# Reordering the blocks of a pass on TensorE in a windowed-attention and feed-forward kernel

## The chip, the cores and the metric

One Trainium2 chip, of which the program uses one core. The metric is the device time of one execution in microseconds; lower is better. Inputs and outputs lie in the chip's memory.

## The reference

The input x is 2 x 2048 x 256 in f32. One layer of attention and one feed-forward layer are computed, each with a layernorm before it and one behind it, whose result is added to x:

```python
x = x + layernorm(attention(layernorm(x)))
x = x + layernorm(ffn(layernorm(x)))
```

The attention has 16 heads of 64. Scores outside a band of 64 positions to each side are not left out but are zero, so they still count in the softmax:

```python
Q, K, V = x @ Wq + bq, x @ Wk + bk, x @ Wv + bv      # 256 -> 1024, 16 heads
columns = where(abs(j - i) <= 64, Q @ K.T, 0.0)
out = softmax(columns) @ V;  return out @ Wo + bo     # 1024 -> 256
```

The feed-forward part (silu(gate) * up, then down, hidden size 768, weights as integers over 127) comes after the attention and is not touched by the change.

## The kernel before

**Tiling.** The 4096 tokens are cut into 16 chunks of 256 (two tiles of 128). The 16 heads are taken as 8 pairs. A pair k = 8 c + p means head pair p of chunk c, so there are 128 of them; two pairs are a macro, 64 in all, and four macros are a chunk. Each matmul on f32 data of the projections, scores and output projection is made of three products of a high and a low part (THREE), to keep the accuracy; every product of the projections therefore stands twice, in a hi and a lo form, and each result in PSUM is read by ScalarE (rounded to the high part, hi_done) and then by VectorE (the rest, lo_done).

**The work of a pass.** TensorE's program is written out by hand: setup, then the function macro (L805) for m_ = 0 to 62 (L871), then a tail that ends the attention while the feed-forward weights are prepared (L874 to L902). I call one call of macro a pass. It works at several stages of the pipeline at once: it projects queries and keys for the next macro (project_qk, L597, pairs 2m+2 and 2m+3, which I call A and B), computes the scores of the current one (scores, L667), and handles the macro two behind (LAG = 2): it transposes its softmax weights (transpose_weights, L656, pairs A and B) and multiplies them by the values (weights_times_values, L687). It also projects one piece of values (project_v, L618), and by the position j in the chunk it transposes x (j = 0 and 3, L646), transposes the sums r (j = 2, L704), or begins with the output projection of the chunk before (j = 3, L717). In the first passes small pieces of setup stand between (sum_values, turn_sums, make_g).

The order of a pass before is: output projection where there is one, transposes A, projection A, transposes B, projection B, transposes of x or r, values, scores (both pairs), weights times values (both pairs).

**The other engines' lists** are also written by hand, and run in order; they meet through semaphores.
- VectorE (macro, L1191): masks of both pairs of the macro before (mask, L1111: four masked copies out of the scores' banks with a maximum each, and neg_m), at j = 3 normalise_x and the normalisers; then second_weights_out of pair A of two behind (L1128, the copy of the transposed weights out of PSUM, signal pt_b), values_out (L1103, the copy of the value piece that TensorE projected in the pass before, signal v_done), output_lo (L1135), qk_lo of pair A (L1075), normalisers A, second_weights_out of pair B, normalisers B, x_lo or rt_low, qk_lo of pair B.
- ScalarE (macro, L966): exponentials of pair A of the macro before, output_hi, qk_hi A, first_weights_out A (signal pt_a), two exponentials of pair B, first_weights_out B, two more exponentials, x_hi or rt_out, qk_hi B.
- GpSimd (macro, L1353): scale_weights of both pairs of the macro before (L1326), at j = 3 y_power, at j = 0 the residual (L1347), which adds y to x_res.

**PSUM.** There are eight banks. Two, ps_proj, are shared by all projections in turn: the item at place n of the written order of projections (ORDER, built at L91: in each pass A, B, values) uses bank n % 2, so before an item is computed, the item two places earlier must have been emptied:

```python
n = ORDER.index(item) - 2                     # wait_bank, L592
pe.wait_ge(*((lo_done, qk_count(old[1])) if old[0] == "qk" else (v_done, v_count(*old[1:]))))
```

For projection A the item two earlier is projection B of the pass before, for projection B it is the value piece of the pass before, for the values it is projection A of the same pass. Four banks, ps_st, hold the scores of a pair and later its transposed weights: two for each parity of k. Transposes of pair k wait for its weights from GpSimd and for the mask of pair k + 2, the last user of the same two banks (L658, L659):

```python
pe.wait_ge(weights_done, k + 1)
pe.wait_ge(masked, 4 * min(k + 3, 2 * MACROS))
```

The scores of pair k wait for both copies of the transposed weights of pair k - 4 (pt_a, pt_b), and so do weights times values of pair k for its own (L690, L691). One bank, ps_o (named ps_row in the trace, like ps_misc), takes the product of weights and values, and ps_misc everything small and the output projection.

Of the kernel before, what the change touches and what calls it, by code (L numbers as in the profile page):

```python
# [88 lines left out]
def swapped(t):  # L89

    return t % KEY_SLOTS == KEY_SLOTS - 1  # L91
# [12 lines left out]
def value_piece(m):  # L104

    c, j = divmod(m, PER_CHUNK)
    block, half = 2 * c + 2 + j % 2, j // 2
    return (block, half) if block <= TILES else None
# [346 lines left out]
def attention(nc, dram, x_res, ident, half_neg, w, keep, ffn):  # L455
    ctx = ExitStack()
    with ctx:
# [91 lines left out]
        def item_bank(item):  # L549
            return ps_proj[ORDER.index(item) % 2]  # L550

        def qk_count(k):

            return len(FIRST_KEYS) + k + 1

        def v_count(block, half):

            return sum(x[0] == "v" for x in ORDER[:item_count(("v", block, half))])
# [5 lines left out]
        def xnt_count(c, half):  # L564

            return KE * c + half + 1

        def in_range(macro):
            return 0 <= macro < MACROS

        def pairs_of(macro):
            return 2 * macro, 2 * macro + 1

        def key_window(tensor, p, t):

            if swapped(t):
                return tensor[:, p, :].rearrange("r (t c) -> r t c", t=KEY_SLOTS)[:, 0:KEY_SLOTS:2, :]
            at = t % KEY_SLOTS * P
            return tensor[:, p, at:at + WIN]

        def as_window(cols, t):

            return cols.rearrange("r (t c) -> r t c", t=2) if swapped(t) else cols
# [5 lines left out]
        def _(pe):  # L589
            def wait_bank(item):  # L590

                n = ORDER.index(item) - 2  # L592
                if n >= len(FIRST_KEYS) + len(FIRST_VALUES):
                    old = ORDER[n]
                    pe.wait_ge(*((lo_done, qk_count(old[1])) if old[0] == "qk" else (v_done, v_count(*old[1:]))))

            def project_qk(k):  # L597

                c, p = divmod(k, PAIRS)
                dst = item_bank(("qk", k))  # L600
                wait_bank(("qk", k))
                pe.wait_ge(xnt_lo, xnt_count(c, 1))
                for n, (a, b) in enumerate(THREE):
                    for kx in range(KE):
                        nc.tensor.matmul(dst[:, 0:CHUNK], w["q", a][:, kx, p * P:(p + 1) * P], xnt[b][:, c % 2, kx, 0:CHUNK],  # L605
                                         start=(n + kx == 0), stop=(n == 2 and kx == KE - 1))
                turned = swapped(2 * c + 1)
                for n, (a, b) in enumerate(THREE):
                    for kx in range(KE):
                        moving, to = xnt[b][:, c % 2, kx, HALF:XW], dst[:, CHUNK:2 * CHUNK]  # L610
                        if turned:
                            moving = moving.rearrange("r (t c) -> r t c", t=2)[:, ::-1, :]
                            to = to.rearrange("r (t c) -> r t c", t=2)
                        last = nc.tensor.matmul(to, w["k", a][:, kx, p * P:(p + 1) * P], moving,  # L614
                                                start=(n + kx == 0), stop=(n == 2 and kx == KE - 1))
                last.then_inc(proj_mm, 1)
# [50 lines left out]
            def scores(k):  # L667

                pe.wait_ge(lo_done, qk_count(k))
                c, p = divmod(k, PAIRS)  # L670
                if k >= 2 * LAG:
                    pe.wait_ge(pt_a, k - 2 * LAG + 1)
                    pe.wait_ge(pt_b, k - 2 * LAG + 1)
                elif k >= 2:
                    pe.wait_ge(masked, 4 * (k - 2) + 4)
                for tile in range(2):
                    t = 2 * c + tile
                    for n, (a, b) in enumerate(THREE):
                        for h in range(2):
                            rows = slice(h * HEAD_DIM, (h + 1) * HEAD_DIM)  # L680
                            last = nc.tensor.matmul(as_window(ps_st[k % 2][h][:, tile * WIN:(tile + 1) * WIN], t),  # L681
                                                    q[a][rows, k % SLOTS, tile * P:(tile + 1) * P],
                                                    key_window(key[b][rows, :, :], p, t),
                                                    start=(n == 0), stop=(n == 2))
                last.then_inc(scores_mm, 1)

            def weights_times_values(k):  # L687

                c, p = divmod(k, PAIRS)
                pe.wait_ge(pt_a, k + 1)  # L690
                pe.wait_ge(pt_b, k + 1)  # L691
                pe.wait_ge(v_done, v_count(2 * c + 2, p // PER_CHUNK))
                if k >= 2:
                    pe.wait_ge(ot_lo, k // 2)
                t, out_at = 2 * c, k % 2 * CHUNK
                for j, at, width, to in ((t + 1, 0, 2 * P, 0), (t, 2 * P, P, 0), (t + 2, 3 * P, P, P)):
                    for h in range(2):
                        col = (2 * p + h) * HEAD_DIM
                        last = nc.tensor.matmul(ps_o[h * HEAD_DIM:(h + 1) * HEAD_DIM, out_at + to:out_at + to + width],  # L699
                                                v[:, j % 4, col:col + HEAD_DIM], pt[:, k % 2, h, at:at + width],  # L700
                                                start=(j == t + 1), stop=(j == t + 2), skip_group_check=True)
                last.then_inc(pv_mm, 1)
# [83 lines left out]
            def turn_sums(half):  # L786
                pe.wait_ge(vsum_out, half + 1)
                for p in range(PAIRS // 2):
                    last = nc.tensor.transpose(ps_misc[:, p * BATCH:(p + 1) * BATCH], vsum_row[:, p * P:(p + 1) * P],
                                               ident[0:BATCH, 0:BATCH])  # L790
                last.then_inc(vsum_t, 1)

            def make_g():
                pe.wait_ge(diag_lo, 1)
                for b_ in range(BATCH):
                    dst = ps_misc[0:GROWS, b_ * E:(b_ + 1) * E]
                    for p in range(PAIRS):
                        at = (b_ * PAIRS + p) * GROWS
                        for n, (a, b) in enumerate(THREE):
                            nc.tensor.matmul(dst, diag_part[a][:, at:at + GROWS], w["o", b][:, p, :],  # L800
                                             start=(p + n == 0), stop=False)
                    last = nc.tensor.matmul(dst, last_row, bo_row, start=False, stop=True)
                last.then_inc(g_mm, 1)

            def macro(m_):  # L805
                c, j = divmod(m_, PER_CHUNK)
                behind = m_ - LAG
                if j == 3 and c >= 1:
                    output_projection(c - 1)
                if m_ in (1, 2):  # L810
                    sum_values(m_ - 1)
                if m_ == 3:
                    make_g()
                if in_range(behind):
                    transpose_weights(2 * behind)
                if in_range(m_ + 1):
                    project_qk(2 * m_ + 2)
                if m_ == 0:
                    transpose_x(1, 0)
                if m_ in (1, 2):  # L820
                    turn_sums(m_ - 1)
                if in_range(behind):
                    transpose_weights(2 * behind + 1)
                if in_range(m_ + 1):
                    project_qk(2 * m_ + 3)
                if j == 0 and c + 1 < CHUNKS:
                    transpose_x(c + 1, 1)
                if j == 2 and c >= 1:
                    transpose_r(c - 1)
                if j == 3 and c + 2 < CHUNKS:  # L830
                    transpose_x(c + 2, 0)
                if value_piece(m_):
                    project_v(*value_piece(m_))
                if m_ == 0:
                    turn_rows()
                for k in pairs_of(m_):
                    scores(k)
                if in_range(behind):
                    for k in pairs_of(behind):
                        weights_times_values(k)  # L840

            def turn_weights(*groups):
                for at in groups:
# [27 lines left out]
            for m_ in range(MACROS - 1):  # L871
                macro(m_)
# [871 lines left out]
```

## Time and profile before

| what | value |
|---|---|
| runs shown | 963.1 and 963.22 us, median 963.16 us |
| profiled execution | 963.33 us |
| its span, first to last instruction | 961.5 us |
| granted TensorE clock, mean | 0.992 |

The profile is of one execution. The span is what the profiler saw between the first and the last instruction; the execution's own time has 1.8 us more around it. The granted clock is the share of TensorE's full clock that it was given; 1.00 is 2.4 GHz and 0.50 is 1.2 GHz. In the timelines the columns are start, length (both in us), engine, line, operation, what is written and read, count, and in brackets the idle time of the engine just before, with what ended it. Ends of matmuls are modelled, so that a matmul's recorded length reaches over the start of the next one. MATMUL rows of L681 are the scores, L699 weights times values, L663 the transposes of weights, L605 and L614 the query and key halves of project_qk, L627 the values, L729 and L731 the output projection. The custom instruction of L1121 on VectorE is the mask.

### The profile page before, as it was taken

The page shows a single profiled execution, that of the slowest core. Times are in us where ns is not written, and L with a number is a line of the kernel's source. Part 1 is how long each engine was busy: PE and PEld are TensorE (multiplying, and loading weights), DVE is VectorE, ACT ScalarE, POOL GpSimd, SP SyncE. Part 2 cuts the span into 40 slices and gives each one's busy share as a digit, 9 for nine tenths or more (in the row PEclk, how much of TensorE's full clock was granted, in tenths as well). Part 3 has the DMA queues.
Part 4 walks back from the last instruction along what each step waited for, and adds up shares of the span by engine and source line. Part 5 has one row for each costly group of instructions (what it writes and reads, how often), then busy time and mean ns, then how long its engine had stood idle before and what let it go on. Part 6 is the DMA issues. An engine that isn't in the chain of part 4 may idle for free. (4 is left out here: it accounts for less than half of the span.)

```text
span 961.5 us, 23750 instructions
## 1 busy us (share of the span) xinstructions
PE 922.0 (96%) x8031; PEld 808.3 (84%) x8031; DVE 764.9 (80%) x2898; ACT 596.2 (62%) x1845; POOL 422.0 (44%) x791
## 2 busy tenths in 40 slices
PE   5899999999999999999999999999999997999995
PEld 3578998989898988889898989898988786888885
DVE  5766878787878788797878787878787886878875
ACT  4255757576667575766666666767575675555553
POOL 3413345353544443535344444444353633345344
PEclk9899999999999999999999999999999999999998
DMA  9100000000000000000000000000000020000001
GB/s 323 47 2 4 3 1 2 2 2 2 2 1 2 2 2 1 2 1 2 2 2 2 2 2 2 1 2 2 2 2 2 17 84 1 23 22 34 31 22 44
DMA packets 12771, 16.90 MB, mean 18 GB/s; under 512 B 556, under 2 KB 11461, under 8 KB 12664
## 3 DMA queue, kind: packets, MB, share of 16 engines
q1 hardware_dynamic: 11960, 13.35, 4.1%
q10 hardware_dynamic: 704, 2.17, 0.6%
q8 instruction: 61, 1.00, 0.5%
q14 instruction: 46, 0.38, 0.1%
HBM read 11.22 MB, written 4.19 MB: 16 GB/s over the span
## 5 line engine op out<-in xcount | busy, mean ns | idle before, releaser
L1339 POOL TENSOR_SCALAR s<-s,neg_em,inv 128x256 f32<-128x256 f32 x512 | 279.9, 561 | 0.1
L926 ACT ACTIVATE s<-s,neg_m 128x256 f32<-128x256 f32 x512 | 254.4, 501 | 0.0
L1121 DVE CUSTOM_DVE_ANT_0 s<-ps_st,masks 128x256 f32<-128x256 f32 x512 | 186.2, 419 | 0.6 <-issue 0.6
L1336 POOL TENSOR_TENSOR r<-em,inv 128x12 f32<-128x12 f32 x128 | 27.4, 214 | 355.3 <-DVE inv L1153 355.3
L663 PE MATMUL ps_st<-ident,s 128*128 128x128 f32 x1024 | 134.7, 275 | 3.6 <-DVE m L1121 2.6
L924 ACT ACTIVATE em<-neg_m 128x4 f32<-128x4 f32 x128 | 26.6, 208 | 175.8 <-DVE neg_m L1126 175.8
L699 PE MATMUL ps_row<-pt,v 128*64 128x128 f32 (+1 forms) x1536 | 125.3, 312 | 0.7 <-DVE ot_lo L1139 0.7
L663 PEld LDWEIGHTS ps_st<-ident,s 128*128 128x128 f32 x1024 | 112.8, 141 | 13.5 <-issue 7.6
L1133 DVE COPY pt<-ps_st 128x512 f32<-128x512 f32 x128 | 87.4, 684 | 35.8 <-PE ps_st L663 33.9
L699 PEld LDWEIGHTS ps_row<-pt,v 128*64 128x64 f32 x1536 | 91.4, 137 | 27.7 <-issue 1.1
L926 ACT ACTIVATION_READ_ACCUMULATOR s<-s,neg_m 128x1 f32 x512 | 98.4, 192 | 0.0
L1072 DVE SCALAR_TENSOR_TENSOR q_lo<-ps_proj,bias_col,q_hi 128x256 fp32r<-128x256 f32 x128 | 61.9, 484 | 34.7 <-ACT key_hi L908 34.1
L908 ACT ACTIVATE q_hi<-ps_proj,bias_col 128x256 fp32r<-128x256 f32 x128 | 60.9, 476 | 43.1 <-PE ps_proj L614 43.1
L681 PE MATMUL ps_st<-key_hi,q_hi 64*128 64x256 f32 x512 | 78.9, 304 | 0.2
L940 ACT COPY pt<-ps_st 128x512 f32<-128x512 f32 x128 | 72.8, 584 | 0.1
L681 PE MATMUL ps_st<-key_lo,q_hi 64*128 64x256 f32 x512 | 71.9, 276 | 0.0
L681 PE MATMUL ps_st<-key_hi,q_lo 64*128 64x256 f32 x512 | 71.8, 276 | 0.0
L605 PE MATMUL ps_proj<-xnt_hi,wq_hi 128*128 128x256 f32 x256 | 62.9, 328 | 7.1 <-POOL pt L1377 4.0
L729 PE MATMUL ps_row<-wo_hi,ot_hi 128*128 128x256 f32 x240 | 68.1, 284 | 0.0
L681 PEld LDWEIGHTS ps_st<-key_hi,q_hi 64*128 64x128 f32 x512 | 48.1, 183 | 23.1 <-issue 22.9
L729 PE MATMUL ps_row<-wo_hi,ot_lo 128*128 128x256 f32 x240 | 66.5, 277 | 0.0
L729 PE MATMUL ps_row<-wo_lo,ot_hi 128*128 128x256 f32 x240 | 66.5, 277 | 0.0
(244 smaller groups left out, 2383.3 us busy)
## 6 DMA issues: line engine op xcount, KB each, us to landing
x_res<-in_x SPq DMA_DIRECT2D x8, 512.0 KB, 10.3
out<-f_y SPq DMA_DIRECT2D x16, 256.0 KB, 2.1
raw_k<-in_wk ACTq DMA_DIRECT2D x1, 1024.0 KB, 7.9
raw_v<-in_wv SPq DMA_DIRECT2D x1, 1024.0 KB, 10.3
raw_q<-in_wq ACTq DMA_DIRECT2D x1, 1024.0 KB, 11.4
raw_o<-in_wo SPq DMA_DIRECT2D x1, 1024.0 KB, 10.4
f_int_gate<-in_w_gate SPq DMA_DIRECT2D x1, 768.0 KB, 4.8
f_int_up<-in_w_up SPq DMA_DIRECT2D x1, 768.0 KB, 8.1
```

The source lines that it names most:

```text
L605: nc.tensor.matmul(dst[:, 0:CHUNK], w["q", a][:, kx, p * P:(p + 1) * P], xnt[b][:, c % 2, kx, 0:CHUNK], start=(n + kx == 0), stop=(n == 2 ...
L663: last = nc.tensor.transpose(ps_st[k % 2][h][:, n * P:(n + 1) * P], s[:, k % SLOTS, 2 * tile + h, at:at + P], ident[:, :])
L681: last = nc.tensor.matmul(as_window(ps_st[k % 2][h][:, tile * WIN:(tile + 1) * WIN], t), q[a][rows, k % SLOTS, tile * P:(tile + 1) * P], k ...
L699: last = nc.tensor.matmul(ps_o[h * HEAD_DIM:(h + 1) * HEAD_DIM, out_at + to:out_at + to + width], v[:, j % 4, col:col + HEAD_DIM], pt[:, k ...
L729: nc.tensor.matmul(dst, ot[a][:, p, cols], w["o", b][:, p, :], start=(p == 0 and n == 0), stop=False)
L908: return nc.scalar.activation(dst, src, ACT.Identity, bias=bias)
L926: last = nc.scalar.activation(s[:, slot, u, :], s[:, slot, u, :], ACT.Exp, bias=neg_m[:, slot, u:u + 1], accum_out=total[:, slot, u:u + 1])
L940: nc.scalar.copy(pt[:, k % 2, 0, :], ps_st[k % 2][0][:, :]).then_inc(pt_a, 1)
L1072: return nc.vector.scalar_tensor_tensor(out=dst, in0=src, scalar=bias, in1=hi.bitcast(F32), op0=ALU.add, op1=ALU.subtract)
L1121: nc.vector.tensor_tensor_reduce(out=s[:, slot, u, :], in0=ps_st[k % 2][h][:, tile * WIN:(tile + 1) * WIN], in1=masks[:, at:at + WIN], sca ...
L1133: nc.vector.tensor_copy(pt[:, k % 2, 1, :], ps_st[k % 2][1][:, :]).then_inc(pt_b, 1)
L1339: last = nc.gpsimd.tensor_scalar(s[:, slot, u, :], s[:, slot, u, :], neg_em[:, slot, u:u + 1], inv[:, slot, u:u + 1], ALU.add, ALU.mult)
```

## The change

Only the list of TensorE in macro changes. Projection A moves ahead of transposes A, projection B ahead of transposes B, and weights times values ahead of the scores. So a pass becomes: output projection where there is one, projection A, transposes A, projection B, transposes B, transposes of x or r, values, weights times values, scores. The instructions, their operands, their waits and the lists of the other engines stay as they are, and so do the written orders of the projections (ORDER) and of ps_misc (MISC), and the tail behind the passes.

```diff
--- before.py
+++ after.py
@@ -811,18 +811,18 @@
                     sum_values(m_ - 1)
                 if m_ == 3:
                     make_g()
+                if in_range(m_ + 1):
+                    project_qk(2 * m_ + 2)
                 if in_range(behind):
                     transpose_weights(2 * behind)
-                if in_range(m_ + 1):
-                    project_qk(2 * m_ + 2)
                 if m_ == 0:
                     transpose_x(1, 0)
                 if m_ in (1, 2):
                     turn_sums(m_ - 1)
+                if in_range(m_ + 1):
+                    project_qk(2 * m_ + 3)
                 if in_range(behind):
                     transpose_weights(2 * behind + 1)
-                if in_range(m_ + 1):
-                    project_qk(2 * m_ + 3)
                 if j == 0 and c + 1 < CHUNKS:
                     transpose_x(c + 1, 1)
                 if j == 2 and c >= 1:
@@ -833,11 +833,11 @@
                     project_v(*value_piece(m_))
                 if m_ == 0:
                     turn_rows()
-                for k in pairs_of(m_):
-                    scores(k)
                 if in_range(behind):
                     for k in pairs_of(behind):
                         weights_times_values(k)
+                for k in pairs_of(m_):
+                    scores(k)
 
             def turn_weights(*groups):
                 for at in groups:
```

## Rows read from the trace of the kernel before

**Rows 1.** The page, part 1: busy time, share of the span, instructions.

```profile
PE 922.0 (96%) x8031; PEld 808.3 (84%) x8031; DVE 764.9 (80%) x2898; ACT 596.2 (62%) x1845; POOL 422.0 (44%) x791
```

**Rows 2.** TensorE's waits from 60 to 800 us: waited for, total, times, longest.

```profile
PE ps_proj L605 <- DVE v L1109: 3.1, 14, 0.2
```

**Rows 3.** Timeline of TensorE, one pass with transposes of x, scores to scores.

```profile
459.58 0.39 PE L681 MATMUL ps_st<-key_hi,q_hi 64*128 64x256 f32 x2
...
461.19 1.96 PE L699 MATMUL ps_row<-pt,v 128*64 128x256 f32 x24
463.08 1.09 PE L663 MATMUL ps_st<-ident,s 128*128 128x128 f32 x8
463.93 0.49 PE L605 MATMUL ps_proj<-xnt_hi,wq_hi 128*128 128x256 f32 x2
...
465.46 1.03 PE L663 MATMUL ps_st<-ident,s 128*128 128x128 f32 x8
466.25 0.49 PE L605 MATMUL ps_proj<-xnt_hi,wq_hi 128*128 128x256 f32 x2
...
468.01 0.71 PE L627 MATMUL ps_proj<-wv_hi,xnt_hi 128*128 128x512 f32 x2
...
469.58 0.39 PE L681 MATMUL ps_st<-key_hi,q_hi 64*128 64x256 f32 x2
```

**Rows 4.** Timeline of TensorE, the chunk's other three passes, first rows of blocks.

```profile
476.69 0.51 PE L605 MATMUL ps_proj<-xnt_hi,wq_hi 128*128 128x256 f32 x2 [0.22 <-DVE v L1109]
...
479.81 0.39 PE L681 MATMUL ps_st<-key_hi,q_hi 64*128 64x256 f32 x2
...
489.77 0.39 PE L681 MATMUL ps_st<-key_hi,q_hi 64*128 64x256 f32 x2
...
493.27 0.39 PE L729 MATMUL ps_row<-wo_hi,ot_hi 128*128 128x256 f32 x1
...
499.09 1.04 PE L663 MATMUL ps_st<-ident,s 128*128 128x128 f32 x8
...
505.51 0.39 PE L681 MATMUL ps_st<-key_hi,q_hi 64*128 64x256 f32 x2
```

**Rows 5.** Timeline of VectorE: masks' begin and end, the two copies.

```profile
460.70 0.06 DVE L1068 MEMSET y_small<- 128x1 f32 x1 [0.33 <-PE ps_st L681]
...
463.89 0.17 DVE L1126 TENSOR_SCALAR neg_m<-m 128x4 f32<-128x4 f32 x1
...
475.96 0.68 DVE L1109 COPY v<-ps_proj 128x512 f32<-128x512 f32 x1
...
500.17 0.69 DVE L1133 COPY pt<-ps_st 128x512 f32<-128x512 f32 x1 [2.04 <-PE ps_st L663]
500.77 0.68 DVE L1109 COPY v<-ps_proj 128x512 f32<-128x512 f32 x1
```

**Rows 6.** Timeline of TensorE, begin of the last scores.

```profile
754.47 0.38 PE L681 MATMUL ps_st<-key_hi,q_hi 64*128 64x256 f32 x2
...
765.98 0.38 PE L681 MATMUL ps_st<-key_hi,q_hi 64*128 64x256 f32 x2
...
772.37 0.39 PE L681 MATMUL ps_st<-key_hi,q_hi 64*128 64x256 f32 x2
```

**Rows 7.** Timeline of ScalarE and VectorE: a copy of pair B, a last low part.

```profile
488.38 0.58 ACT L940 COPY pt<-ps_st 128x512 f32<-128x512 f32 x1
...
491.38 0.48 DVE L1072 SCALAR_TENSOR_TENSOR key_lo<-ps_proj,bias_col,key_hi 128x256 fp32r<-128x256 f32 x1
```

**Rows 8.** Timeline of GpSimd and VectorE: the residual and a neg_m.

```profile
472.56 1.27 POOL L1350 TENSOR_TENSOR x_res<-x_res,y 128x512 f32<-128x512 f32 x1
...
472.90 0.96 DVE L1126 TENSOR_SCALAR neg_m<-m 128x4 f32<-128x4 f32 x1
```

**Rows 9.** Windows: stretch, length, busy (x) per engine, PEclk, DMA share, GB/s.

```profile
36.00:48.00 12.00, 7.97 (x37) 6.08 (x36) 5.76 (x18) 1.08 (x3) 2.57 (x9) 0.72 0.00 0
...
760.00:780.00 20.00, 19.30 (x186) 17.56 (x184) 17.69 (x78) 15.85 (x55) 10.36 (x21) 1.00 0.35 119
```

## The prediction

> **What bounds the kernel now.** I read the page first: TensorE is busy for 96% of the span [rows 1], so an edit that only reorders its work can win almost nothing and can lose whatever waits it brings in. Next the list of TensorE's waits between 60 and 800 us, where the passes lie: its longest entry is 3.1 us in 14 waits, all of a query/key projection (L605) for VectorE's copy of a value piece (v, L1109), 0.2 us at most each time [rows 2]. That small wait is the one to look at, since it shows which dependency is nearest to TensorE already. Then TensorE's timeline, from which I take the length of each block as the distance from its start to the next block's start (recorded ends overlap, so they are not added). In the pass from 459.58: scores 1.61, weights times values 1.89, transposes A 0.85, projection A 1.53, transposes B 0.79, projection B 1.52 and transposes of x 0.24 (together 1.76, from 466.25 to 468.01, a projection being 1.52), values 1.57; 10.00 from scores to scores [rows 3]. The four passes of a chunk take 10.00, 10.23, 9.96 and 15.74, the last with the output projection, 5.82 of it; 45.93 together [rows 3, 4].
>
> **What the change touches.** No instruction is added or removed, no DMA moves, and only TensorE's list changes. The other engines keep their lists, and those lists decide. Three orders are new.
>
> First, projection B now comes directly behind transposes A. Its PSUM bank is the one that the values of the pass before went to (wait_bank: the item two earlier in the written order). VectorE empties that bank with values_out, which in its own list stands behind second_weights_out of pair A, and that copy needs transposes A complete. So transposes A, two VectorE copies and projection B are a strict chain. Before, projection A and transposes B, 1.53 + 0.79 = 2.32 us of work, lay over the two copies; now nothing does. The chain's length: from the start of the transposes to the start of the first copy 1.08 (499.09 to 500.17), to the second 0.60 (500.77) [rows 4, 5], that one lasts 0.68, and where TensorE waited for it before, it started 0.05 after the copy's end (475.96 + 0.68 = 476.64, then 476.69) [rows 4, 5]. So 2.41 us from the start of transposes A to projection B, of which the transposes fill 0.79: a stall of at least 1.62 us in every pass.
>
> Second, the stall can be longer, because the copies stand behind both masks in VectorE's list, and the masks follow the scores. In an undelayed pass the masks start 1.12 after the scores (459.58 to 460.70) and VectorE is through with them at 3.19 + 0.08 later (463.89) [rows 3, 5], so 4.39 after the start of the scores. In the new order the transposes start at 1.61 + 1.53 = 3.14 and could release the copy at 4.22. The masks are later by 0.17, so they set it in the passes without an output projection. Transposes A themselves need only the first mask (about 1.12 + 1.6 = 2.7), so projection A, 1.53, covers what weights times values, 1.89, covered before.
>
> Third, weights times values now stands behind the values, and needs the B copies of the same pass. In time from the scores: transposes B start at 7.25, the VectorE copy lies from 8.3 to 9.0, ScalarE's is earlier, and pair B's product comes at about 10.8. No wait; if that cover went, the price would be the lateness of one 0.68 us copy. The scores at the end need copies of pair A and B too, long done.
>
> **The sum, by passes (time from scores to scores).**
> Pass without output projection: scores 1.61, projection A 1.53, transposes A from 3.14; first copy 4.39, second 4.99, its end 5.67, projection B at 5.72; transposes B 7.24; x 8.03; values 8.27; weights times values 9.84; next scores 11.73. Against 10.00: +1.73. The next pass has no x transposes: 11.49 against 10.23, +1.26 (it had a wait for v of about 0.45 before, which the new figure contains already). The third has the small transposes of r, some 0.13 by the difference: 11.62 against 9.96, +1.66.
> Pass with output projection: scores 1.61, output projection 5.82, projection A at 7.43, transposes A 8.96. The masks are long over, so only the chain counts: projection B at 8.96 + 2.41 = 11.37, transposes B 12.89, x 13.68, values 13.92, weights times values 15.49, scores 17.38, against 15.74: +1.64.
> One chunk: 1.73 + 1.26 + 1.66 + 1.64 = +6.29. Passes 4 to 59 are 14 chunks: 88.1 us.
> Passes 2, 3, 60 and 61 are the rest in which transposes exist; I take 1.1 each for them, 4.5, as they had waits before or cover from setup work (pass 61 has no value piece behind it). In pass 62 the bank is not held by values, so there is no stall, and the pass, 11.51 before [rows 6], comes to 1.61 + 1.53 + 0.85 + 1.52 + 0.79 + 0.13 + 1.57 + 1.89 = 9.9: -1.6. After the last pass the scores of the final macro wait for pair 122's copies, which hang on the masks; weights times values lay under that wait (6.39 from scores to scores [rows 6]) and no longer does; I take +1.
> Sum 88.1 + 4.5 - 1.6 + 1 = 92. The profiled execution took 963.3 (span 961.5 and 1.8 around it), 0.2 above the median of the runs. 963.3 + 92 = **1055 us**.
>
> Not shown by any row is what the new neighbours cost (scores to projection A, values to weights times values, that to scores). The same block starts 0.79 to 0.85 after its predecessor depending on neighbours [rows 3], so a change of 0.06 each way; with three new borders, 0.2 either way per pass, 12 us over 60. That gives 1043 to 1067 for this case alone.
>
> **What else must keep up.** The closed loop through ScalarE: transposes B, its copy, two exponentials, the next query/key cast, VectorE's low parts. From ScalarE's copy to the end of key_lo it took 3.48 us (488.38 to 491.38 + 0.48) [rows 7]. In the new pass the copy starts at about 7.9, x's cast adds 0.43, so VectorE is free at about 11.8, and the next masks are due at 11.73 + 1.12 = 12.85. A cover of 1.0 us.
>
> **Rivals.**
> 1. The residual falls into the chain. Once a chunk GpSimd adds y into x_res (1.27 us) and in the trace VectorE's neg_m, begun inside it, took 0.96 instead of 0.17 [rows 8]. In my schedule the inverse for pair B is ready at 10.35, GpSimd scales until 12.7, and the residual lies 1.0 to 2.3 after the next scores; the first neg_m comes at 2.66. A miss by 0.4. If it is hit, that pass's chain is 0.8 longer, 14 times: 1066. For it: the cover is smaller than the uncertainty of a chain of ten instructions. Against it: every step of that chain was taken from rows. The rule fits the Trainium skill, SBUF — State Buffer, section "Who interferes with whom", by which a VectorE instruction in a two-port mode and a GpSimd one shut each other out for the whole instruction; by it the price is what remains of the residual, up to 1.27.
> 2. The clock falls. After a wait of 4.0 us the granted clock was 0.72 over 36 to 48 us, while waits up to 1.2 us (760 to 780) left it at 1.00 [rows 9]. If waits of 1.6 to 1.8 us did to each pass what that long one did (0.28 of 12 us lost), it would be 3.4 us a pass, 60 times 3.4 = 200 more: about 1260. I give it little, since the waits are nearer to those that left the clock alone. The Trainium skill, TensorE: Matmul & The Clock Gate, section "A second HAM failure mode: psum-queue depth-cycling", speaks for it: a kernel whose TensorE rests briefly but often between groups of matmuls paid for a falling clock again and again. No run here shows it yet.
> 3. The loop through ScalarE closes. If the 1.0 us cover is an overestimate by 2 us, masks and with them every pass are 1 us later: 1055 + 60 = 1115. Against it: the loop had only 10.0 us in the old pass and managed.
> 4. Not slower. VectorE would have to finish the value copy before TensorE asks. It decides at one point: projection B starting 0.8 rather than 2.4 after transposes A. Then the old waits for v (3.1 in all [rows 2]) and the late masks of the last passes, together some 10 us at most, would be regained: 953. VectorE's list and the bank order both speak against it, as the first copy reads what the transposes write. It needs a bank or order other than that written.
>
> **Chances.** The forecast, 1055 in its own range of 1043 to 1067: 0.76. Rival 1 (1066): 0.12. Rival 2: 0.03. Rival 3, or a part of it: 0.05. Rival 4: 0.02. The rest, 0.02, a smaller loss than 19 us (2%, which is about what a measurement of this kernel tells from none). Range 1040 to 1074: it takes in the case's own bounds and rival 1 with a few us of misjudged borders; rivals 2 to 4 are left out. Faster by over 2% 0.01, within 2% 0.03, slower by over 2% 0.96.
>
> **What would show it.** In the waits of TensorE: projection L605 for v L1109 some 60 times, 1.3 to 1.8 us each by the record (recorded ends hide about 0.25 of a gap), about 90 us in all, and nothing else above 5 us between 60 and 800. Block starts in a pass as listed: projection B 2.4 to 2.6 after transposes A, scores to scores 11.7, 11.5, 11.6, 17.4. VectorE idle ahead of mask, granted clock 1.00 in all stretches of passes. Rival 1: a neg_m near 1 us in one pass of four and that pass above 12. Rival 2: a clock below 0.95 in the passes. It is wrong if projection B follows transposes A within a microsecond, or if the time is lost at another wait, at the values (key_lo) or at weights times values (pt, ot_lo).

## The result and the profile after

The changed kernel took 1066.16 us (median of 2 runs, 1063.61 and 1068.71) against 963.16: a ratio of 1.107, interval 1.103 to 1.111. Four more runs of it, beside the kernel before on the same chip, gave 1065.28 (1064.62 to 1065.88) against 964.73, ratio 1.104, interval 1.102 to 1.106. The profiled execution took 1063.61, its span is 1061.7, which is 100.2 us more than before.

First the page of the changed kernel, parts 1 and 2.

```profile
PE 935.5 (88%) x8031; PEld 812.2 (76%) x8031; DVE 772.5 (73%) x2898; ACT 600.6 (57%) x1845; POOL 421.6 (40%) x791
...
PE   5898888888888888888888888888888889899996
...
PEclk9899999999999999999999999999999999999998
```

The count of instructions is unchanged and TensorE's share fell from 96% [rows 1] to 88%: the same work with gaps in it, spread evenly over all the passes. Busy time rose by 13.5 us although no work was added; a matmul's recorded end reaches into the gap behind it, about 0.25 us of each here (1.81 of real gap recorded as 1.56, below). Where the gaps come from is in TensorE's waits from 60 to 900 us (waited for; total, times, longest):

```profile
PE ps_proj L605 <- DVE v L1109: 91.3, 60, 1.9
PE ps_st L663 <- DVE m L1121: 1.7, 2, 1.1
PE ps_proj L627 <- DVE key_lo L1072: 1.5, 2, 0.9
PE ps_row L699 <- DVE ot_lo L1139: 0.7, 1, 0.7
```

The wait for v, 3.1 us in 14 times before [rows 2], is now 91.3 us in 60 by the recorded ends, once in every pass in which a value piece must leave the bank and weights are transposed. Nothing else grew to 2 us. One pass on TensorE's timeline, to be laid beside [rows 3] (it has no transposes of x):

```profile
634.97 0.39 PE L681 MATMUL ps_st<-key_hi,q_hi 64*128 64x256 f32 x2
...
636.58 0.50 PE L605 MATMUL ps_proj<-xnt_hi,wq_hi 128*128 128x256 f32 x2
...
638.11 1.04 PE L663 MATMUL ps_st<-ident,s 128*128 128x128 f32 x8
640.71 0.50 PE L605 MATMUL ps_proj<-xnt_hi,wq_hi 128*128 128x256 f32 x2 [1.56 <-DVE v L1109]
...
642.23 1.03 PE L663 MATMUL ps_st<-ident,s 128*128 128x128 f32 x8
643.02 0.71 PE L627 MATMUL ps_proj<-wv_hi,xnt_hi 128*128 128x512 f32 x2
...
644.57 1.96 PE L699 MATMUL ps_row<-pt,v 128*64 128x256 f32 x24
646.46 0.38 PE L681 MATMUL ps_st<-key_hi,q_hi 64*128 64x256 f32 x2
```

And VectorE in the same pass, beside [rows 5]:

```profile
636.09 0.06 DVE L1068 MEMSET y_small<- 128x1 f32 x1 [1.34 <-PE ps_st L681]
...
639.28 0.17 DVE L1126 TENSOR_SCALAR neg_m<-m 128x4 f32<-128x4 f32 x1
639.36 0.69 DVE L1133 COPY pt<-ps_st 128x512 f32<-128x512 f32 x1
639.97 0.68 DVE L1109 COPY v<-ps_proj 128x512 f32<-128x512 f32 x1
```

Scores at 634.97, masks from 1.12 to 4.39 after them, where the copy of the transposed weights begins without a gap, then the copy of v, which ends at 640.65; projection B starts at 640.71. It stands 2.60 after transposes A, of which 0.79 are their own length: 1.81 us of real gap, recorded as 1.56. The four passes of a chunk take 11.84, 11.49, 11.74 and 17.39 us, by the starts of the scores (646.46 to 698.93 holds one of each): 52.47 against 45.93 [rows 3, 4].

### The profile page after: what moved, and what is told of

Same layout as the page of the kernel before. It is cut to its first block and busy times, and to the rows that moved or that the text cites. A ratio compares the mean times of both kernels' runs of the same rounds, so it can differ in the third digit from the quotient of the medians.

```text
span 1061.7 us, 23750 instructions
## 1 busy us (share of the span) xinstructions
PE 935.5 (88%) x8031; PEld 812.2 (76%) x8031; DVE 772.5 (73%) x2898; ACT 600.6 (57%) x1845; POOL 421.6 (40%) x791
## 5 line engine op out<-in xcount | busy, mean ns | idle before, releaser
L605 PE MATMUL ps_proj<-xnt_hi,wq_hi 128*128 128x256 f32 x256 | 63.5, 330 | 95.3 <-DVE v L1109 91.3
L605 PEld LDWEIGHTS ps_proj<-xnt_hi,wq_hi 128*128 128x128 f32 x256 | 38.9, 190 | 117.3 <-DVE v L1109 105.4
L663 PEld LDWEIGHTS ps_st<-ident,s 128*128 128x128 f32 x1024 | 115.3, 141 | 2.3 <-issue 2.2
L1068 DVE MEMSET y_small<- 128x1 f32 x143 | 8.4, 59 | 85.4 <-PE ps_st L681 85.4
## 6 DMA issues: line engine op xcount, KB each, us to landing
raw_o<-in_wo SPq DMA_DIRECT2D x1, 1024.0 KB, 10.4
```

The lines of the kernel that those rows point to most:

```text
L663: last = nc.tensor.transpose(ps_st[k % 2][h][:, n * P:(n + 1) * P], s[:, k % SLOTS, 2 * tile + h, at:at + P], ident[:, :])
```

## The experiments

In each, "passes" are the times from one block of scores to the next, and the changed kernel's are 11.84, 11.49, 11.74 and 17.39.

**1. The changed kernel again.**

> The changed kernel as it is, to see how far its runs lie apart. Its two runs were 1063.6 and 1068.7 us, and the trace of the first holds one pass of 13.44 us in which the granted clock fell to 0.50 behind a wait of 2.2 us for v. Theory A (the waits themselves, about 1.8 us each, are the loss, and the clock falls only in single passes): 1062 to 1070, each fallen clock costing about 2 us. Theory B (the clock is a large part of the loss): runs tens of us apart, and the granted clock below 0.98.

1065.28 us, within 1064.6 to 1065.9, granted clock 0.990 in each run and 1.00 over 60 to 850 us. Theory A holds. The one slow pass of the first trace is worth reading, since it is what one of the rivals was about:

```profile
795.50 1.05 PE L663 MATMUL ps_st<-ident,s 128*128 128x128 f32 x8
798.45 0.59 PE L605 MATMUL ps_proj<-xnt_hi,wq_hi 128*128 128x256 f32 x2 [1.90 <-DVE v L1109]
798.85 0.64 PE L605 MATMUL ps_proj<-xnt_lo,wq_hi 128*128 128x256 f32 x2
799.28 0.63 PE L605 MATMUL ps_proj<-xnt_hi,wq_lo 128*128 128x256 f32 x2
```

The windows of this stretch (busy time with counts of TensorE, its weight loads, VectorE, ScalarE and GpSimd, then granted clock, DMA share, GB/s):

```profile
797.00:799.00 2.00, 0.55 (x3) 0.55 (x4) 1.97 (x5) 2.00 (x8) 0.00 (x0) 0.93 0.00 0
799.00:801.00 2.00, 2.00 (x12) 2.00 (x11) 1.18 (x5) 1.51 (x6) 0.70 (x2) 0.50 0.00 0
801.00:803.00 2.00, 2.00 (x12) 1.92 (x12) 0.37 (x1) 0.92 (x3) 1.64 (x4) 0.71 0.00 0
```

VectorE's masks began 0.33 late, so the gap before projection B was 2.16 us instead of 1.81, and behind it the granted clock was 0.50, which is 1.2 GHz: the pairs of matmuls stand 0.43 apart instead of 0.24, and the pass took 13.44. Such a gap does not always do it. Another pass of the same trace has one just as long, 2.95 from transposes A to projection B, and the clock behind it stayed at 1.00 (the last line is a window):

```profile
439.11 1.06 PE L663 MATMUL ps_st<-ident,s 128*128 128x128 f32 x8
...
442.06 0.50 PE L605 MATMUL ps_proj<-xnt_hi,wq_hi 128*128 128x256 f32 x2 [1.90 <-DVE v L1109]
...
443.00:445.00 2.00, 2.00 (x19) 1.96 (x18) 1.14 (x6) 1.91 (x8) 1.09 (x3) 1.00 0.03 8
```

The trace of this experiment repeats it: one pass of 13.43, and one with an equal gap that was spared.

**2. Only the projections moved** (the scores stay ahead of weights times values; the lines are against the changed kernel).

```diff
+                for k in pairs_of(m_):
+                    scores(k)
                 if in_range(behind):
                     for k in pairs_of(behind):
                         weights_times_values(k)
-                for k in pairs_of(m_):
-                    scores(k)
```

> Only the first half of the change: projections ahead of their transposes, the scores still ahead of weights times values. Theory A (copy chain: transposes A, two VectorE copies, projection B): the chain of 2.41 us from transposes A to projection B stays whole in every pass, but the masks are over in time, so passes of 11.65, 11.3, 11.5 and 17.4; 0.6 a chunk less than the changed kernel, about 1055. Rival (the masks, late because the scores are last): the loss goes with them, 975 or less.

1052.34 us, ratio 1.091 (1.090 to 1.093). Passes 11.66, 11.32, 11.55 and 17.4 to 17.5; the wait for v is 82.9 us in 60, and projection B stands 2.42 after transposes A in all four kinds of pass:

```profile
256.17 1.04 PE L663 MATMUL ps_st<-ident,s 128*128 128x128 f32 x8
258.59 0.51 PE L605 MATMUL ps_proj<-xnt_hi,wq_hi 128*128 128x256 f32 x2 [1.38 <-DVE v L1109]
```

The masks being over, only the chain of two copies is left, and this half by itself costs 87.6 us, where the whole change costs 100.6 in these runs. It came out 3 below the 1055 expected. The rival falls.

**3. Only weights times values and scores exchanged** (against the kernel before).

```diff
-                for k in pairs_of(m_):
-                    scores(k)
                 if in_range(behind):
                     for k in pairs_of(behind):
                         weights_times_values(k)
+                for k in pairs_of(m_):
+                    scores(k)
```

> Only the second half: weights times values ahead of the scores, transposes still ahead of projections. Theory A: no wait for v to speak of, since projection A and transposes B cover the copies; but transposes A stand directly behind the scores and wait for the first mask until 2.70 us after the scores' start instead of 1.61, in three passes of four (the output projection covers the fourth): passes of 11.1, 10.85, 10.95, 15.7, some 2.7 a chunk, about 1004. Rival (this half is harmless): 963. Rival (this half carries most): above 1030.

1005.69 us, ratio 1.043 (1.041 to 1.045). Scores and transposes A of one pass:

```profile
290.33 0.39 PE L681 MATMUL ps_st<-key_hi,q_hi 64*128 64x256 f32 x2
...
293.10 1.06 PE L663 MATMUL ps_st<-ident,s 128*128 128x128 f32 x8 [1.09 <-DVE m L1121]
```

The transposes wait until 2.77 after the scores; TensorE's wait for the masks is 51.9 us in 47, and none for v is in the list. Passes 11.1, 10.8, 11.0 and 15.8. So each half of the change costs by itself, 88 and 41 us, yet both together only 101: in the whole change, projection A stands between the scores and transposes A and covers the first mask, so the second half's own wait is not there.

**4. The copy of v ahead of the copy of transposed weights A** on VectorE, in the changed kernel.

```diff
+                if in_range(masked_now) and value_piece(masked_now):
+                    values_out(*value_piece(masked_now))
                 if in_range(behind):
                     second_weights_out(2 * behind)
-                if in_range(masked_now) and value_piece(masked_now):
-                    values_out(*value_piece(masked_now))
```

> The changed kernel, with VectorE's copy of the values ahead of its copy of transposed weights A, so projection B no longer hangs on transposes A. Theory A: passes with output projection lose the whole stall (1.62), the other three still wait for the masks (4.39 after the scores) and one copy, 0.60 less than before: 3.4 a chunk, 51 in all, about 1013. Rival (the wait is for the bank's copy as such, wherever it stands, or PE is held by something else): within 10 of the changed kernel.

1012.74 us, ratio 1.049 (1.048 to 1.051). Projection B stands 0.79 after transposes A in the passes with output projection and 2.00 in the others, for 2.42 and 2.60; passes 11.24, 10.92, 11.13 and 15.85. One of each:

```profile
246.38 1.03 PE L663 MATMUL ps_st<-ident,s 128*128 128x128 f32 x8
248.38 0.51 PE L605 MATMUL ps_proj<-xnt_hi,wq_hi 128*128 128x256 f32 x2 [0.96 <-DVE v L1109]
...
285.49 1.04 PE L663 MATMUL ps_st<-ident,s 128*128 128x128 f32 x8
286.28 0.48 PE L605 MATMUL ps_proj<-xnt_hi,wq_hi 128*128 128x256 f32 x2
```

This takes one link out of the chain without touching TensorE's list, and 52.5 us go with it. The copy of the weights as a link is shown.

**5. The copy of v between the two masks**, in the changed kernel.

```diff
-                    for k in pairs_of(masked_now):
-                        mask(k)
+                    mask(2 * masked_now)
+                    if value_piece(masked_now):
+                        values_out(*value_piece(masked_now))
+                    mask(2 * masked_now + 1)
...
-                if in_range(masked_now) and value_piece(masked_now):
-                    values_out(*value_piece(masked_now))
```

> The changed kernel, with VectorE's copy of the values between its two masks. Theory A: the bank is free 3.4 us after the scores' start, before transposes A end (3.99), so the wait for v is gone in all passes. The next thing that is late is the low part of projection A (key_lo), ready about 7.1, for which the values (due 6.6) wait some 0.5: passes of 10.5 three times and 15.9, about 985. Rival (the clock fell with the waits and the order is better than the old one): 963 or less.

994.71 us, ratio 1.031 (1.029 to 1.034): the named successor is right, its size was taken 10 us too small. No wait for v is left; this is:

```profile
PE ps_proj L627 <- DVE key_lo L1072: 27.5, 45, 1.1
```

Passes 10.69, 10.79, 10.69 and 15.76. In the pass read, key_lo ended 7.16 after the scores (481.27 to 488.43) and the values began at 7.22, for the 7.1 that I had worked with; I had also rounded the passes down to 10.5. Together that is 0.2 to 0.3 in each of 45 passes.

**6. The same edit in the kernel before.**

> The kernel before, with the copy of the values between the masks. It takes away the wait for v of some 0.46 us in one pass of each chunk. Theory A (VectorE and ScalarE's own loop of some 9.9 us a pass is as long as TensorE's work): TensorE then waits for the first mask in the next pass instead, 961 to 964. Rival (TensorE alone bounds): 14 times 0.46 less, 957.

965.43 us (962.38 to 967.01 in 12 runs) against 963.81, ratio 1.000 (0.999 to 1.002). The median lies 1.4 above the range of theory A, within the spread of the runs; the rival's 957 falls. The wait for v is gone and TensorE's wait for the masks is 7.9 us in 17, for 2.6 before: what is taken away at one wait comes back at the other. It comes back in the same pass, at transposes B, which need the second mask, and not in the next pass as expected. This does not show that VectorE's and ScalarE's loop is a second bound. The pass with the wait for v is the one in which neg_m falls inside the residual and takes 0.96 instead of 0.17 [rows 4, 8]; in the trace of this experiment it takes 0.93 there. In the kernel before, projection B stood 1.25 after transposes B instead of 0.79, a wait of 0.46, which is less than the 0.79 that neg_m lost. By this estimate there would be no such wait without the residual; no run here takes the residual away.

**7. Transposes B ahead of projection B**, in the changed kernel.

```diff
-                if in_range(m_ + 1):
-                    project_qk(2 * m_ + 3)
                 if in_range(behind):
                     transpose_weights(2 * behind + 1)
+                if in_range(m_ + 1):
+                    project_qk(2 * m_ + 3)
```

> The changed kernel, with transposes B ahead of projection B (projection A, transposes A, transposes B, projection B). Theory A: the chain of copies is as long, but transposes B (0.79 and a border of 0.08) now lie over it: 0.8 to 0.9 less in each of 60 passes, about 1013. Rival (masks): transposes B need the second mask, so nothing is won, 1060 or more.

1012.58 us, ratio 1.050 (1.047 to 1.052). Projection B starts as late as ever, 2.42 and 2.59 after transposes A, and each pass is 0.8 to 0.9 shorter by the block that now lies in the gap:

```profile
246.65 1.03 PE L663 MATMUL ps_st<-ident,s 128*128 128x128 f32 x8
247.93 1.06 PE L663 MATMUL ps_st<-ident,s 128*128 128x128 f32 x8 [0.24 <-DVE m L1121]
249.24 0.51 PE L605 MATMUL ps_proj<-xnt_hi,wq_hi 128*128 128x256 f32 x2 [0.25 <-DVE v L1109]
```

The rival was right that transposes B need the second mask (TensorE waits 13.9 us for masks, 47 times), but that wait lies inside the gap, and the distance to projection B stays 2.59, so the rival's 1060 falls. This is the plainest test: the gap is a fixed length of time, which work can fill.

**8. and 9. The copy of v in eight and in four instructions**, in the changed kernel.

```diff
+                part = VH // 8
+                for i in range(8):
+                    last = nc.vector.tensor_copy(v[:, block % 4, half * VH + i * part:half * VH + (i + 1) * part],
+                                                 item_bank(item)[:, i * part:(i + 1) * part])
+                last.then_inc(v_done, 1)
```

> The changed kernel, with the copy of the values made of eight instructions of 64 columns instead of one of 512, which makes it some 0.5 us longer by my estimate from the small instructions' spacing. Theory A with a steady clock: each of 60 passes longer by just that, 30 us, about 1095. Theory C (a wait over 2.1 us, as in the single slow pass of the changed kernel, makes the granted clock fall): the waits are 2.3 then, and each pass loses up to 1.6 more, up to 1190, with a granted clock well below 0.99.

> The changed kernel, with the copy of the values in four instructions of 128 columns. Eight instructions made the chain 0.45 us longer (3.04 for 2.59), so four should make it 0.19 longer: 60 times 0.19 is 12 us, 1077, if the clock stays as in the changed kernel, where 1 or 2 passes of 60 lose 1.7 us behind the wait. In the kernel with eight, 43 of 59 passes lost 1.7 us. Theory C (the longer the wait, the more passes lose their clock): between those two, 5 to 30 passes, so 1080 to 1130. Rival (a sharp edge above 2.2 us): 1077.

With eight: 1160.43 us, ratio 1.203 (1.199 to 1.206), granted clock 0.928. With four: 1085.19 (1079.67 to 1089.04), ratio 1.125 (1.122 to 1.127), clock 0.978. The windows of the kernel with eight, 200 to 400 us:

```profile
200.00:400.00 200.00, 174.63 (x1490) 156.20 (x1487) 127.96 (x599) 100.76 (x341) 69.02 (x139) 0.91 0.01 1
```

Projection B now stands 3.04 after transposes A (2.79 with four), 0.45 and 0.19 more than in the changed kernel. One pass with eight:

```profile
353.17 1.03 PE L663 MATMUL ps_st<-ident,s 128*128 128x128 f32 x8
...
356.20 0.79 PE L605 MATMUL ps_proj<-xnt_hi,wq_hi 128*128 128x256 f32 x2 [2.00 <-DVE v L1111]
```

That makes 27 and 11 us in 60 passes. The rest is the clock. I counted, of the 60 passes with a wait for v, those in which the granted clock from projection B to the next scores had fallen (it was below 0.8 in these and 1.00 in all others), and took how much longer that way was than the shortest of its kind in the three kernels:

| kernel | gap in passes without output projection: passes, fallen | gap with it: passes, fallen | fallen, of 60 | lost in them |
|---|---|---|---|---|
| changed | 1.80 us: 40, 0 | 1.63 us: 15, 0 | 1 | 1.6 us |
| copy in 4 | 1.99 us: 40, 8 | 1.82 us: 15, 0 | 10 | 16.4 us |
| copy in 8 | 2.25 us: 43, 36 | 2.08 us: 15, 6 | 44 | 70.7 us |

The middle columns leave out a few passes with another gap. (Pass 3 is counted with those that have an output projection: its gap is as long as theirs.) By its length alone pass 62 would be counted too, in each of the three kernels; it is the second of the "1 or 2 passes" of the expectation. It is long for another reason: its values wait for key_lo, at a granted clock of 1.00. In the changed kernel:

```profile
863.70 0.73 PE L627 MATMUL ps_proj<-wv_hi,xnt_hi 128*128 128x512 f32 x2 [0.52 <-DVE key_lo L1072]
```

27 and 69.1 (70.7 less the changed kernel's 1.6) make 96, and the kernel with eight is 95 above the changed one; 11 and 14.8 make 26, and the profiled execution with four (span 1087.2) is 23.2 above that of experiment 1 (1064.0). So the share of passes with a fallen clock grows with the gap, without a sharp edge: at 1.99 and at 2.25 us some passes fall and others do not, and a wait over 2.1 us, as theory C was first put, is not needed. Why one pass falls and the next, with the same gap, does not, is left open.

**10. Copy of v between the masks, and the parts of projection A ahead of those of the attention's output** on ScalarE and VectorE.

```diff
-                if in_range(out):
-                    output_hi(out)
                 if in_range(m_ + 1):
                     qk_hi(2 * m_ + 2)
+                if in_range(out):
+                    output_hi(out)
...
-                if in_range(out):
-                    output_lo(out)
                 if in_range(m_ + 1):
                     qk_lo(2 * m_ + 2)
+                if in_range(out):
+                    output_lo(out)
```

> The order of the change, with the copy of the values between the masks and, on ScalarE and VectorE, the high and low parts of projection A ahead of those of the attention's output. In the kernel with the copy between the masks alone, the values waited for key_lo (27.5 us in 45 waits recorded) and key_lo for ScalarE's key_hi. Theory A: key_lo comes about 0.5 us earlier and the wait shrinks by that in 45 passes, 22 us or somewhat more, 967 to 975. Rival (something else in the new order holds it, so that it can't come near the old one): above 985. Rival (the new order is the better one once the lists fit it): below 960.

981.02 us, ratio 1.018 (1.017 to 1.020): between the two numbers given for theory A and its rival. The wait for key_lo fell from 27.5 us in 45 to 11.3 in 19, and passes are 10.21, 10.21 and 15.75, half a microsecond shorter, except one in each chunk, which is 10.90. In that one the residual has moved into the masks. GpSimd:

```profile
483.94 1.29 POOL L1350 TENSOR_TENSOR x_res<-x_res,y 128x512 f32<-128x512 f32 x1
```

and VectorE:

```profile
484.38 0.87 DVE L1126 TENSOR_SCALAR neg_m<-m 128x4 f32<-128x4 f32 x1
485.17 0.68 DVE L1109 COPY v<-ps_proj 128x512 f32<-128x512 f32 x1
```

So the new order can be brought from 10.4% to 1.8% behind the old by fitting two other lists to it, but no version of it that I ran reaches the old. A loss of 1.8% counts as the same by the 2% that the prediction uses, but its interval lies wholly on the slower side.

## Why the prediction came out as it did

**The wait and its place** were as forecast. The chain from transposes A over two copies to projection B was put at 2.41 us and is 2.42 in the passes with output projection; with the masks in front it was put at 5.72 - 3.14 = 2.58 and is 2.59. Experiments 4 and 7 show that it is this chain (remove a link, fill the gap), experiment 2 that it needs only the first half of the change. The cover named for the first mask, projection A, is shown by experiment 3, in which it is absent and the wait for the masks is there.

**The size was 8.5 us short** of the profiled execution (1055 for 1063.6) and 11 of the median, which lies in the stated range. That the median, 1066.16, is the figure given for rival 1 is chance: the traces have nothing of rival 1 in them (below). The term that was mis-sized is the 14 chunks: +6.29 each, 88.1 us, was forecast; from the scores at 92.60 to those at 734.94 the kernel before took 642.34, the changed one 736.77 from 97.84 to 834.61, so 94.4. Of the 6.3 missing, 3.4 are borders: an undisturbed chunk takes 52.46 by its four passes, 0.24 more than the sum. Behind transposes B the transposes of x or r start after 0.87, not the 0.79 that I had used, in three passes a chunk; in the one with output projection that is made up for by projection A, which lasts 1.45 there and not 1.53, and the other passes have a few hundredths more. I had called such borders unknown and left them at zero instead of taking a value. Most of the rest is the pass with the fallen clock, 13.44 for 11.49, and two in which VectorE was late (12.09 and 11.87 for 11.74). That fallen clock also contradicts the forecast of a granted clock of 1.00 in all passes. The remaining 2 are in the ends: passes 2, 3 and 60 to 62 with the tail and the setup were put at +3.9 and are +5.8. Of that, 0.8 is pass 62, put at 9.9 us: it took 10.70, as the values wait there for key_lo; another 0.7 is pass 3, put at +1.1, which took 18.53 for 16.77.

**Rival 1, the residual in the chain,** did not happen, and by the margin stated. It was put from 1.0 to 2.3 after the scores; in one pass read it lay from 1.01 to 2.30 (792.37 to 793.38 and 1.29 long), and the longest neg_m of the whole trace is 0.40 us, for the 1.29 of before. The residual that holds neg_m in the kernel before [rows 8] is out of its way in the changed one. The mechanism itself is real: in experiment 10 neg_m falls inside the residual, takes 0.87, ends with it to 0.02, and that pass is 0.7 longer than its neighbours. The rule in the Trainium skill, SBUF — State Buffer, section "Who interferes with whom", is that a VectorE instruction in a two-port mode and a GpSimd one shut each other out for the whole instruction. The trace agrees: neg_m took what was left of the residual's 1.29.

**Rival 2, the clock,** was given 0.03 with the argument that waits of 1.6 to 1.8 us are nearer to those that left the clock alone. The changed kernel bears that out, with 1 pass of 60 touched, behind a gap of 2.16. But experiments 8 and 9 show how near it was: 0.19 us more in the gap and 10 of 60 passes pay 1.6 us each, 0.45 more and 44 do. The price that I gave, 3.4 us a pass, was too high by a factor of two: 1.61 (70.7 over 44). The Trainium skill, TensorE: Matmul & The Clock Gate, section "A second HAM failure mode: psum-queue depth-cycling", tells of a kernel that rests briefly but often and pays for a falling clock again and again. That is what experiments 8 and 9 show; the changed kernel stands just short of it. The range's upper end, 1074, left no room for it, and was safe by less than it seemed.

**Rival 3, the loop through ScalarE,** did not close. VectorE stood idle before the masks for want of scores, 85.4 us in 60 in all, so the cover was there: 1.34 us in the pass shown, for 1.0 forecast.

**Rival 4, not slower,** named the point at which it would decide: projection B 0.8 after transposes A. Experiment 5 brings it there (0.79) and the kernel is still 3.1% behind, as the values then wait for key_lo. So the rival's own price, 953, was wrong too: with v out of the way, the new order still puts the values nearer to the scores (6.6 us for 8.4) than VectorE's and ScalarE's lists allow.

## What to carry to other kernels

When blocks of a full engine are reordered, don't ask how much work moves but which pairs of blocks were kept apart by it: follow each wait of a moved block through the list of the engine that answers it, since everything ahead of the answer in that list is part of the wait. A short wait already in the list of the kernel before (here 0.2 us for v) points at the pair that the reordering will open. And price a repeated gap on TensorE twice, for its length and for the clock: here 1.8 us a pass cost its length, 2.25 cost its length and 1.6 more in most passes.

## What the runs showed of the hardware

- The granted clock does not fall at one length of gap. With gaps of 1.80, 1.99 and 2.25 us in passes with otherwise equal TensorE work, 0 of 40, 8 of 40 and 36 of 43 passes ran partly at 1.2 GHz. I expected a sharp edge to be possible; there is none within this half microsecond. Of two passes of the changed kernel with a gap of 2.16 us, one fell. Where in a pass the fall begins also varies from pass to pass, from projection B itself to transposes B behind it.
- The runs spread with it: four runs of the changed kernel lay within 1.3 us (its first two were 5.1 apart), four with the copy in four instructions within 9.4. Their mean granted clocks go with the times: 0.987 for 1079.67, 0.984 for 1083.92, 0.981 for 1086.46 and 0.978 for 1089.04.
- Cutting a copy of 128x512 from PSUM into eight costs 0.45 us, into four 0.19: some 0.064 us for each instruction more.
- The same two blocks have another distance depending on what they are: the transposes of a pair's weights last 0.79 between a projection and a projection or the values, 0.87 where further transposes follow, and 0.85 where they follow weights times values. A border of 0.08 over 42 to 60 passes is worth 3 to 5 us, by this estimate a third to half of a percent.
